# Attention and MLP block: values of two halves in one stretch, a new table of jobs, six banks of exponentials

**Profiler page.** The page is one execution under the profiler, slowest core; times in us unless marked ns, Lnnn a source line. Parts: engine busy times, 40 slices in busy tenths (PEclk is TensorE's granted clock), DMA queues, the critical chain, the costliest instruction groups (busy, mean ns, idle before and its releaser), DMA issues.

```text
span 1451.2 us, 41653 instructions
## 1 busy us (share of the span) xinstructions
PE 1439.9 (99%) x16170; PEld 976.7 (67%) x16170; DVE 1356.9 (93%) x3489; ACT 1227.7 (85%) x1365; POOL 757.3 (52%) x753
## 2 busy tenths in 40 slices
PE   8999999999999999999999999999999999999999
PEld 4566666666676666666666676666766666666666
DVE  6899999999999999999999999999999999999996
ACT  5688888888888898888888888888888888888874
POOL 5565465555655566554655555466554655543410
PEclk9999999999999999999999999999999999999999
DMA  5999999999999999999999999999999999999992
GB/s 201 371 403 384 395 400 389 385 399 382 405 381 395 395 381 404 383 393 395 384 397 374 404 392 391 398 380 405 381 387 388 394 402 378 403 379 395 390 401 107
DMA packets 80867, 550.41 MB, mean 379 GB/s; under 512 B 9376, under 2 KB 10528, under 8 KB 15136
## 3 DMA queue, kind: packets, MB, share of 16 engines
q1 hardware_dynamic: 80240, 547.06, 97.2%
q10 hardware_dynamic: 432, 0.69, 0.2%
HBM read 274.57 MB, written 273.15 MB: 377 GB/s over the span
## 4 chain that ended last, share of the span: by engine, by line
PE 96%; ACT 1%; DMA 1%; DVE 1%; issue 0%; POOL 0%; SPq 0%; POOLq 0%
PE ps_pt L850 36%; PE ps_av L864 19%; PE ps_pos L826 15%; PE ps_job L753 12%; PE ps_job L717 4%; PE ps_job L707 3%; PE ps_job L732 2%; PE ps_con L838 1%; PE ps_job L728 1%; PE ps_job L740 1%; PE ps_job L723 1%; ACT pt_sb L511 1%; DMA sc_sb<-shift 1%; PE ps_job L734 0%; PE ps_job L736 0%; PE ps_pos L850 0%
## 5 line engine op out<-in xcount | busy, mean ns | idle before, releaser
L670 DVE CUSTOM_DVE_ANT_0 sc_sb<-ps_con,sc_sb 128x512 f32<-128x512 f32 x1024 | 662.2, 683 | 63.3 <-PE ps_con L838 59.6
L497 ACT COPY pos_sb<-ps_pos 128x1024 f32<-128x1024 f32 x510 | 518.4, 1016 | 179.3 <-PE ps_pos L826 172.3
L678 DVE TENSOR_SCALAR sc_sb<-sc_sb,nmax 128x512 f32<-128x512 f32 x1024 | 629.2, 646 | 0.1
L850 PE MATMUL ps_pt<-c_sb,sc_sb 128*128 128x128 f32 x4048 | 553.5, 280 | 1.9 <-ACT pt_sb L511 1.1
L511 ACT ACTIVATE pt_sb<-ps_pt 128x1024 f32<-128x1024 f32 x506 | 519.6, 1027 | 17.6 <-PE ps_pt L850 16.3
L850 PEld LDWEIGHTS ps_pt<-c_sb,sc_sb 128*128 128x128 f32 x4048 | 433.9, 141 | 126.5 <-issue 95.7
L864 PE MATMUL ps_av<-pt_sb,v_sb 128*9 128x128 f32 x8192 | 320.0, 274 | 0.1
L864 PEld LDWEIGHTS ps_av<-pt_sb,v_sb 128*9 128x9 f32 x8192 | 172.8, 90 | 184.5 <-issue 182.2
L838 PE MATMUL ps_con<-k_stack,q_stack 26*128 26x512 f32 x1024 | 265.5, 496 | 1.8 <-DVE nmax L670 1.8
L403 POOL CAST h<-act_sb 128x512 fp32r<-128x512 f32 x128 | 78.4, 612 | 357.5 <-ACT act_sb L480 355.1
L826 PE MATMUL ps_pos<-p_stack,q_stack 26*128 26x512 f32 x1024 | 259.9, 496 | 1.0 <-ACT pos_sb L497 0.7
(11 more groups left out here) (116 smaller groups left out, 1017.1 us busy)
## 6 DMA issues: line engine op xcount, KB each, us to landing
shift<-pos_sb SPq DMA_DIRECT2D x256, 1026.0 KB, 7.9
sc_sb<-shift SPq DMA_DIRECT2D x256, 1024.0 KB, 9.9
x_sb<-in_x SPq DMA_DIRECT2D x16, 256.0 KB, 9.7
out<-x_sb SPq DMA_DIRECT2D x15, 256.0 KB, 10.5
c_sb<-in_consts ACTq DMA_DIRECT2D x1, 288.0 KB, 6.9
sc_sb<-in_wp SPq DMA_DIRECT2D x1, 256.0 KB, 4.6
sc_sb<-in_stack_w ACTq DMA_DIRECT2D x1, 256.0 KB, 5.8
heads<-in_pe_t SPq DMA_DIRECT2D x1, 256.0 KB, 6.2
```

What stands on the lines that cost most here:

```text
L497: act.copy(to, ps_pos[:, :, :]).then_inc(s_pe, 1)
L670: dve.tensor_tensor_reduce(sc_sb[:, m % N_SC, t, :], ps_con[:, k, :], sc_sb[:, m % N_SC, t, :], -SCALE, 3.4e38, ALU.add, ALU.min, nmax[:, ...
L678: dve.tensor_scalar(sc_sb[:, m % N_SC, t, :], sc_sb[:, m % N_SC, t, :], nmax[:, m % N_SC, t:t + 1], None, ALU.subtract).then_inc(s_sub, 1)
L850: last = pe.transpose(pt_banks(k)[:, j % 2, t * P:(t + 1) * P], sc_sb[:, u % N_SC, t, j * P:(j + 1) * P], id_sb)
```

**Starting point.**

| what | before |
|---|---|
| time, median of 3 runs | 1454.69 us |
| profiled execution | 1453.06 us, span 1451.2 us, granted clock 0.998 |
| TensorE busy | 1439.9 us (99%) |
| VectorE busy | 1356.9 us (93%) |
| ScalarE busy | 1227.7 us (85%) |
| GpSimd busy | 757.3 us (52%) |
| chain that ended last | PE 96%, ACT 1%, DMA 1%, DVE 1% |
| DMA | 550.41 MB, mean 379 GB/s |

**Reference program.**

```python
# x: (16, 512, 128); 16 heads of 8 columns; everything float32
def block(x):
    xn = layernorm(x)
    return x + attn(xn) + ffn(xn)

def attn(x):
    xn = (x - mean(x)) / sqrt(var(x) + 1e-5) * ln_g + ln_b
    q, k, v = (heads_of(xn @ W + bias) for W, bias in ((Wq, bq), (Wk, bk), (Wv, bv)))
    p = heads_of(sinusoidal_pe(512, 128) @ Wp)
    content = einsum('bihd,bjhd->bhij', q + u_bias, k)
    pos = relative_shift(einsum('bihd,jhd->bhij', q + v_bias, p))
    a = softmax((content + pos) * 8 ** -0.5, axis=-1)
    return merge(einsum('bhij,bjhd->bihd', a, v)) @ Wo + bo

def ffn(x):                     # k0 (256, 512), k1 (512, 512), k2 (512, 128) are bool: weight +1 or -1
    h = s0 * (concat([x, -x]) @ sign(k0))
    h = s1 * ((2 * relu(h)) @ sign(k1))
    return s2 * ((2 * relu(h)) @ sign(k2))
```

**Modification.** Values of the two halves of a unit are now made together, in every other half, behind the turn and the job of that half. Near the end (from SINGLE on) they are made one by one as before. For this the exponentials get six banks of 512 columns (three halves) in place of four. The table of jobs is new: long jobs stand in even halves, those without values, and short jobs mostly in odd halves; a job in two parts (L1, L2) has six products in the first part and two in the second, in place of four and four. Loads and stores of x are issued one step later, and the DMA scratch is set to 8192.

```diff
-    N_PT = 4
+    N_PT = 6
...
-                 (7, "PG", 3), (8, "L0", 3), (9, "QG", 2), (11, "KG", 2))
-        FRONT = ((-16, "T1", 0), (-9, "TZ", 0), (-6, "V", 0), (-5, "QG", 0), (-3, "L0", 0), (-1, "KG", 0),
-                 (1, "KG", 1), (2, "QG", 1), (3, "L0", 1), (7, "L0", 2), (9, "QG", 2), (10, "KG", 2), (11, "L0", 3))
-        MIDDLE = ((12, "L1", 0, 2), (14, "KG", 3), (15, "QG", 3), (17, "L1", 1, 2), (20, "L1", 2, 2),
-                  (24, "L1", 3, 2), (36, "L2", 0, 2), (38, "TO", 0), (40, "TO", 1))
+                 (7, "PG", 3), (8, "L0", 3), (9, "QG", 2), (11, "KG", 2), (12, "L1", 0, 2), (14, "QG", 3),
+                 (16, "L1", 1, 2))
+        FRONT = ((-17, "T1", 0), (-11, "TZ", 0), (-7, "L0", 0), (-6, "QG", 0), (-4, "V", 0), (-3, "L0", 1), (-1, "L0", 2),
+                 (0, "KG", 0), (4, "QG", 1), (5, "L0", 3), (6, "KG", 1), (8, "L1", 0, 2), (10, "QG", 2), (12, "L1", 1, 2),
+                 (14, "QG", 3), (16, "KG", 2))
+        MIDDLE = ((18, "L1", 2, 2), (20, "KG", 3), (22, "L1", 3, 2), (34, "L2", 0, 2), (39, "TO", 0), (43, "TO", 1))
+        LONG = 6
...
-        BACK = ((51, "TO", 2), (54, "TO", 3), (60, "TH", 0), (62, "WO", 0), (64, "TY", 0))
+        BACK = ((49, "TO", 2), (56, "TO", 3), (59, "TH", 0), (62, "WO", 0), (65, "TY", 0))
...
-        STATS, NORM_X, NORM_Z = -50, -41, -27
+        STATS, NORM_X, NORM_Z = -47, -41, -27
...
+        SINGLE = 2 * UNITS - 11
...
         def valued(h):
-            return [k - 1 for k in turned(h) if k] + [2 * UNITS - 1] * (h == TURN_AT[-1] + 1)
+            pairs = [v for k in turned(h) if 0 < k < SINGLE and k % 2 == 0 for v in (k - 2, k - 1)]
+            return pairs + [k - 1 for k in turned(h) if k >= SINGLE] + [2 * UNITS - 1] * (h == TURN_AT[-1] + 1)
...
+        def pt_half(k):
+            k = 2 * (k % (N_PT // 2))
+            return pt_sb[:, k:k + 2, :]
...
-                if it >= 2 and slot == 1:
+                if it >= 2 and slot == 2:
...
-                if 1 <= it and it + 2 < B and slot == 4:
+                if 1 <= it and it + 2 < B and slot == 5:
...
-                    wait(act, s_av, k - 1)
-                    act.activation(pt_sb[:, 2 * i:2 * i + 2, :], pt_banks(k)[:, :, :], ACT.Exp, scale=-1.0) \
+                    wait(act, s_av, k - 2)
+                    act.activation(pt_half(k), pt_banks(k)[:, :, :], ACT.Exp, scale=-1.0) \
...
-                first, end = (-(-len(todo) * i // many) for i in (part, part + 1))
+                first, end = (0, len(todo)) if many == 1 else ((0, LONG), (LONG, len(todo)))[part]
...
-                                         pt_sb[:, j, t * P:(t + 1) * P], start=(j == 0), stop=(j == NT - 1))
+                                         pt_half(2 * u + i)[:, j % 2, t * P:(t + 1) * P],
+                                         start=(j == 0), stop=(j == NT - 1))
...
-                for k in products[:1]:
+                for k in products[:2 if products and products[0] < SINGLE - 1 else 1]:
                     values(*divmod(k, 2))
```

More of the change, by code:

```diff
@@ L952 @@
     }
-    nc = bacc.Bacc("TRN2", target_bir_lowering=False, num_devices=1)
+    nc = bacc.Bacc("TRN2", target_bir_lowering=False, num_devices=1, dynamic_dma_scratch_size=8192)
     arrays, args = {}, []
```

**Outcome.** The edit hardly moved the run time (-0.23%).

The kernel after takes 1452.8 us (median) against 1455.6 us before in the same runs: a ratio of 0.9977, 95% interval 0.9968 to 0.9986, or 3.3 us less. The prediction was 1432 us. Ratios leave a few disturbed executions out (1477.6 us was one), so a ratio and two medians can differ slightly.

A forecast was written before the change was run, and what follows sets the result against it. TensorE was taken as the bound (busy 99%, 96% of the chain), VectorE close behind at 93%. About 250 pairs x 0.12 us save 30 us, 7 us is lost: 1454.7 - 23 = 1432 us, range 1414 to 1450 us.

The forecast's parts named there:

- the cost of a stretch is paid once: TensorE's values: 0.12 us on entering or leaving each stretch, so a pair takes 0.98 us in place of 1.10 us.
- the passage into sliced work is not saved: TensorE, full-array products to positions: a half without values still pays about 0.18 us there.
- a quarter is lost, 7 us: Stretches poor in jobs become VectorE's, so 7 us of TensorE's 30 us saving is lost and 23 us stay.
- both kinds of halves come to about 2.3 to 2.9 us: New job table: long jobs in halves without values, short ones beside values, so both kinds last about 2.3 to 2.9 us.
- The strongest other side: 0.12 us belongs to instructions, unsaved; VectorE waits 15 ns more in 512 halves, 8 us: 1463 us; slower by over 0.2%: 0.11.
- The sixth bank of exponentials: Exponentials' banks: the sixth only keeps ScalarE from waiting for values that come a half later; no saving of its own.

**Why the prediction was wrong.**

**Outcome and main cause.** A half is one step of TensorE's fixed order: position and content scores, a turn, perhaps a job, perhaps values; the jobs repeat every 32 halves, and 16 such groups make up the kernel. The change was forecast to bring 1432 us (range 1414 to 1450 us) and brought 1452.8 us, a ratio of 0.9977 (0.9968 to 0.9986). The direction was right, the size wrong by a factor of seven. Making values in pairs did take about 1.9 us in 32 halves, 30 us in all, from TensorE. Waits for VectorE and ScalarE took 29 us back. With the subtraction on VectorE and the exponentials on ScalarE cut to half their columns, the kernel before took 0.9941 of its usual time and the kernel after 0.9769, so there the change is worth 25 us. Without that it is worth 3 us.

**Right: the cost of a stretch is paid once.** A stretch of values took 0.55 us where the streaming was estimated at 0.43 us, and the forecast took the other 0.12 us to be paid once for each stretch. A pair takes 0.99 us, 0.11 us less than two stretches (0.12 us in the means). The Trainium skill's page "TensorEngine Tiling (Array Packing)", section Key Properties, says that a change of the tiling mode drains TensorE. The trace agrees: the extra time goes with the change, not with the instructions.

**Right: the passage into sliced work is not saved.** Six products of an MLP layer followed by positions, with no values between them, take 1.57 us (six times 0.233 us is 1.40 us), so 0.17 us is still paid there; the forecast had 0.18 us. In TensorE's timeline of the kernel after:

```profile
770.07 1.64 PE L763 MATMUL ps_job<-h,w 128*128 128x512 f32 x6
771.64 0.50 PE L836 MATMUL ps_pos<-p_stack,q_stack 26*128 26x512 f32 x1
```

**Wrong, the step that failed: a quarter is lost, 7 us.** The loss was 29 us by TensorE's timeline and 22 us by the comparison of the kernels with less work on VectorE and ScalarE (25 - 3 us). The forecast rested on VectorE's load in stretches of 20 us (19.1 and 19.7 us busy), each some seven halves long. But TensorE can run only one half ahead of VectorE, since the content scores have two banks, so the load counts half by half. Where VectorE had a job, statistics and an eviction together, the next content products waited 0.91 us in every 32 halves; where it emptied a job's bank late, the next job waited 0.36 us, once in every 32 halves. In other halves VectorE waited for content scores all the same (47 us between 100 and 1400 us, 52 us before the change). It can't work ahead.

**Wrong: both kinds of halves come to about 2.3 to 2.9 us.** Halves without values and with a short job or a projection lasted 1.90 and 2.15 us. That mattered, since ScalarE needs to evict the positions and then take the exponentials before the next turn may write: a turn starts no sooner than 2.74 us after the start of the half before, and any half under 2.31 us is followed by a wait. In one half of 32 it was 0.41 us, in four 0.16 us, 1.0 us together. ScalarE was 85% busy by the page before, and the forecast gave it no term.

**The two limits hide each other.** With only ScalarE's exponentials shortened, the kernel after stayed at 1452.8 us; its short halves no longer waited, but VectorE made a later half wait 1.1 us, as two of its subtractions met GpSimd's work and took 2.35 us in place of 1.23 us. With only VectorE's subtraction shortened it fell to 1434.6 us, 12 us under the kernel before with the same cut (1446.6 us). Only with both shortened do 25 of the 30 us show.

**The strongest other side failed in its first half.** The forecast's strongest case for a slower kernel said that the 0.12 us belongs to the instructions and that uneven halves then cost 8 us: 1463 us. The 0.12 us was saved, but uneven halves cost more than 8 us. With pairs on the old table of jobs the kernel took 1464.4 us (ratio 1.0070), with the new table and single values 1466.9 us (1.0087). So the new table is worth some 13 us to the pairs (1.0070 against 0.9977). That this comes of six products of an MLP layer in halves without values and two in those with values is argued, not tested apart.

**The sixth bank of exponentials.** It was forecast only to keep ScalarE from waiting for values. The kernel after has no such wait; what five or four banks would cost was not tried.

**What stays open.** Moving the statistics of the next input two halves later brought 2 us, which is not clear of the noise (ratio 0.9964 with 0.9948 to 0.9979, against 0.9977), and left 0.57 us of the 0.91 us wait, so how much a table without such coincidences could bring is not settled. The loss was not split exactly into VectorE's and ScalarE's parts, since each hides the other. How much of VectorE's part comes from its collisions with GpSimd is not known either.

**What to carry to other kernels.**

A saving on the busiest engine counts only as far as the engines coupled to it by one pair of banks keep up in every half, not in the mean: before pairing or moving work, add up for each half what the others need there, and the time from one half's start to the release of the banks that the next writes (here 2.31 us). To see whether a vanished gain is really there, shorten the suspects' work in both kernels, alone and together, and compare like with like. One suspect alone can show nothing (ScalarE here: no gain) and still hold part of the loss (with VectorE relieved too, 25 us and not 12 us).

**What the runs showed of the hardware.**

- Changing TensorE from full-array products of an MLP layer to four slices exposed 0.17 us: six products before positions took 1.57 us, start to start, and two before values 0.64 us, at 0.233 us each. A stretch of sliced values took 0.12 to 0.13 us more than its streaming once, for 16 instructions (0.55 us) as for 32 (0.99 us); the streaming, 0.43 and 0.86 us, is an estimate from an fp32 product's 0.86 us.
- The same two subtractions of 128x512 on VectorE took 0.87 us with GpSimd idle beside them, 1.23 us, or 2.35 us, depending on a shift of 0.09 us or less against GpSimd's cast and subtraction (0.61 and 1.33 us). The Trainium skill's page "SBUF — State Buffer", section SBUF: two separate sides, says that VectorE and GpSimd share a pair of ports: a GpSimd instruction, or a VectorE one in a mode that uses both ports or with two inputs from SBUF, holds it from its start for the whole instruction, while the other is blocked. The rows fit this, but which one was first is inferred from which one was stretched, as VectorE's record starts 0.04 us ahead of GpSimd's in the 2.35 us case and in one that took 1.22 us. Where GpSimd was first, VectorE's pair ended 0.29 us behind GpSimd's second instruction (880.38 and 880.09 us). Where VectorE's first subtraction was first, GpSimd's cast took 0.80 or 0.90 us in place of 0.61 us, and VectorE's pair ended 0.28 to 0.29 us behind the cast (879.17 and 878.88 us; 792.42 and 792.14 us).
